# Four products of zeros behind each batch of a graph sweep on TensorE

## The chip, the cores and the metric

The kernel runs on one core of a Trainium2 chip. Its engines are TensorE (PE in the profile; its weight loads stand apart as PEld), VectorE (DVE), ScalarE (ACT), GpSimd (POOL) and SyncE (SP), which each work through their own instructions in order and meet at semaphores. The metric is the device time in microseconds of one execution, the median of several runs. Here and below "us" is microseconds.

## The reference

A node table `x` of 50,000 x 64, and 50,000 edges sorted by destination, go through two graph layers. In the first, a normed and rectified `h` is passed three times over the edges, and the mean of the four tables is added to `x`:

```python
h = relu(layernorm(x))
deg = segment_sum(edge_weight, dst); dinv = where(deg > 0, rsqrt(deg), 0)
w = dinv[src] * edge_weight * dinv[dst]
y = h; out = h / 4
for _ in range(3):                       # the three sweeps
    y = segment_sum(y[src] * w[:, None], dst, num_segments=N)
    out = out + y / 4
x = x + out
```

The second layer works on `relu(layernorm(x))`: for each edge a score from two dense layers over the source row, 16 edge features and the destination row, a softmax over the edges of one source, a weighted sum of the destination rows, and a gated (GRU) update of each node that has edges.

## The kernel before, in words

Nodes and edges are cut into 392 tiles of 128 (`NT`). Since the edges are sorted by destination, the edges of one tile fall into few node tiles; a list of 784 steps, each a pair of an edge tile and a node tile, covers them all. Seven steps are a batch (`B`), so a sweep has 112 batches (`NQ`), and eight tiles are a chunk (`GC`), 49 of them.

One sweep is a pipeline over four engines:

- POOL gathers the source rows of each edge tile from a table in DRAM with one indirect DMA (the helper's line L517), 392 in a sweep, into a ring of four chunks. Before chunk c it waits until the batches that read chunk c-4 are done (`s.done`); behind the gathers of chunk c it waits for those of chunk c-1 to land and signals `s.landed` (L572, for the last chunk L574).
- DVE writes for each step a 128 x 128 matrix that has the edge's weight where the edge's destination is the column's node (L1380, seven in a batch), into one of four buffers. It waits for batch q-4 to be done before it writes batch q. In sweeps 0 and 1 it also sorts the edges by source, and in sweep 2 it makes the sum over the tables (L1390 to L1394) and the second norm (L1408 to L1426).
- PE takes for a batch the places of its seven steps from a table into registers (two loads, L872 and L874), waits for the matrices, the gathered rows and free PSUM (L876 to L878), and makes a product of zeros that opens a node chunk (L879), the seven f32 products of 64 columns (L881; each is two passes, so 14 records) and a product of zeros that closes it and signals `s.done` (L883). Node chunk g adds up in PSUM bank g % 4; L879 and L883 write to bank 4 where nothing is opened or closed. Twice for each of seven stages of the sort PE also turns a 128 x 512 block into bank 6 (L905, four transposes).
- ACT scales a finished node chunk out of PSUM (L672) and stores it to the next sweep's table (L675), from which POOL gathers in the next sweep, once all of it is stored.

An exchange stage (L927 to L931 on PE) with the same batches follows, and then the attention stage over 56 batches (L945 to L976 on PE). The order of everything is the order in which each engine's instructions are written; there is no planner. The sweeps' batches on PE are a loop on the chip, four batches to a turn, with the sort's transposes between loops. `zeros_b` is a 128 x 128 bf16 tile of zeros. Bank 7 is used before the sweeps, and in the attention stage after them.

Of the kernel before, what the change touches and what calls it, by code (L numbers as in the profile page):

```python
# [13 lines left out]
P = 128  # L14
# [44 lines left out]
def build(nc, x, src, dst, edge_attr, edge_weight, W_att1, b_att1, W_att2, b_att2, W_lin, b_lin,  # L59
          W_ih, b_ih, W_hh, b_hh, out):  # L60
    with ExitStack() as ctx:
        def sb(name, shape, dt=F32):
            return ctx.enter_context(nc.sbuf_tensor(name, shape, dt))
# [149 lines left out]
        ps = [psum[:, k * 512:(k + 1) * 512] for k in range(8)]  # L213
# [6 lines left out]
        int_r = [w_stage[0:1, 0:STEPS].bitcast(I32), tl[0:1, 784:784 + STEPS].bitcast(I32)]  # L220
        tops = lst[:, 0:3 * NQ]
        zeros_b = sb("zeros_b", [P, P // 2]).bitcast(BF16)[:, :]
        steps_t = scr[0:1, 2 * NT:2 * NT + ROW * NQ].bitcast(I32)
        done_t = lst[0:1, 2048:2048 + 3 * P].bitcast(I32)
        row_t = scr[0:1, NT:NT + 3 * NQ]
# [133 lines left out]
        def _(sp):  # L359
# [106 lines left out]
            def for_batch(q, m):  # L466

                if q >= 4:
                    sp.wait_ge(ex_hot, q - 3)
                sp.dma_start(relb[m], rel_flat[q:q + 1, :].to_broadcast([P, B * P])).then_inc(ex_rel[m], 16)  # L470
                if q >= 3:
                    sp.wait_ge(ex_done, q - 2)
                if q >= 2:
                    sp.wait_ge(ex_h[(q - 2) % 4], 16 * ((q - 2) // 4 + 1))
                elif q == 0:
                    sp.wait_ge(ex_h0, 16)
                    sp.wait_ge(n_x, NC)
                _, at_h2 = nc.values_load_multi_w_load_instructions(steps_t[0:1, ROW * q + 22:ROW * q + 23], engines=(SPE,), min_val=0,
                                                                    max_val=IDLE + GW, skip_runtime_bounds_check_because=COUNTED)
                _, row = nc.values_load_multi_w_load_instructions(steps_t[0:1, ROW * q + 21:ROW * q + 22], engines=(SPE,), min_val=0,  # L480
                                                                  max_val=NP - GC * P, skip_runtime_bounds_check_because=COUNTED)
                sp.dma_start(ring_h[:, bass.ds(at_h2[0], GW)],
                             t_h2[bass.ds(row[0], GC * P), :].rearrange("(p i) f -> p (i f)", i=GC)).then_inc(ex_h[m], 16)
# [31 lines left out]
        def _(pool):  # L515
# [34 lines left out]
            for k in range(3):  # L550
                s = SW[k]
                for m in range(4):
                    if k == 0:
                        pool.wait_ge(y_first[m], 16 * (12 + int(m == 0)))
                    else:
                        pool.wait_ge(SW[k - 1].s[m], 16 * (12 + int(m == 0)) + 1)
                pool.sem_inc(order, 1)
                for c in range(NC):
                    m = c % 4
                    if c >= 4:  # L560
                        if m == 0:
                            _, ws = nc.values_load_multi_w_load_instructions(done_t[0:1, P + c - 4:P + c], engines=(POOLE,),
                                                                             min_val=1, max_val=NQ, skip_runtime_bounds_check_because=COUNTED)
                        pool.wait_ge(s.done, ws[m] & 127)
                        pool.sem_inc(order, 1)
                    for i in range(GC):
                        gather(ring[:, (m * GC + i) * D:(m * GC + i + 1) * D], t_y[k], srct_i[:, c * GC + i:c * GC + i + 1], NP - 1, s.g[m])
                    if c == 3 and k == 0:
                        pool.wait_ge(tables, 2)
                    if c:  # L570
                        pool.wait_ge(s.g[(c - 1) % 4], 16 * GC * ((c - 1) // 4 + 1))
                        pool.sem_inc(s.landed, 1)  # L572
                pool.wait_ge(s.g[(NC - 1) % 4], 16 * GC * ((NC - 1) // 4 + 1))
                pool.sem_inc(s.landed, 1)  # L574
# [212 lines left out]
        def _(pe):  # L787
            T = nc.tensor
# [31 lines left out]
            for c in range(4):  # L820
                pe.wait_ge(lists_ready, c + 1)
                for n, rows_k in enumerate((dq_f, dq_i, ew_r)):
                    for h in range(2):
                        mm = T.matmul(ps[2 * n + h][:, 0:NT], rows_k[:, c * P:(c + 1) * P], sel[c][:, h * NT:(h + 1) * NT],
                                      start=c == 0, stop=c == 3)
# [40 lines left out]
            def sweep(k, first, end):  # L866

                s = SW[k]
                with pe.Fori(first // 4, end // 4) as u:
                    for m in range(4):  # L870
                        t = 4 * u + m
                        _, off = nc.values_load_multi_w_load_instructions(steps_t[0:1, bass.ds(ROW * t, 2 * B + 2)], engines=(PEE,),  # L872
                                                                          min_val=0, max_val=IDLE, skip_runtime_bounds_check_because=COUNTED)
                        _, ws = nc.values_load_multi_w_load_instructions(steps_t[0:1, bass.ds(ROW * t + 16, 2)], engines=(PEE,),  # L874
                                                                         min_val=1, max_val=GC * NC + GC, skip_runtime_bounds_check_because=COUNTED)
                        pe.wait_ge(s.hot, B * t + B)  # L876
                        pe.wait_ge(s.landed, ws[0] & 511)
                        pe.wait_ge(s.out, ws[1] & 511)  # L878
                        T.matmul(acc[:, bass.ds(off[2 * B], D)], zeros_b, zeros_b[:, 0:D], start=True, stop=False)  # L879
                        for i in range(B):  # L880
                            T.matmul(acc[:, bass.ds(off[B + i], D)], hotf[m][:, i * P:(i + 1) * P],  # L881
                                     ring_w[:, bass.ds(off[i], D)], start=False, stop=False)
                        T.matmul(acc[:, bass.ds(off[2 * B + 1], D)], zeros_b, zeros_b[:, 0:D], start=False,  # L883
                                 stop=True).then_inc(s.done, 1)

            def begin():

                T.matmul(acc[:, 0:D], zeros_b, zeros_b[:, 0:D], start=True, stop=False)
# [6 lines left out]
            for k in range(3):  # L895
                pe.wait_ge(SW[k].out, 4 * GC)
                if k:
                    pe.wait_ge(SW[k - 1].out, GC * (NC + 4))
                begin()
                at_batch = 0  # L900
                while at_batch < NQ:
                    while j < len(plan) and plan[j] == k * NQ + at_batch:
                        asked()
                        for c in range(4):
                            mm = T.transpose(psC[:, c * P:(c + 1) * P], sx[j % 2][:, c * P:(c + 1) * P], ident[:, :])  # L905
                        mm.then_inc(given, 1)
                        j += 1
                    end = min(plan[j] - k * NQ, NQ) if j < len(plan) else NQ
                    sweep(k, at_batch, end)
                    at_batch = end  # L910
                finish()
# [5 lines left out]
            with pe.Fori(0, NQ // 4) as u:  # L917
                for m in range(4):
                    t = 4 * u + m
                    _, off = nc.values_load_multi_w_load_instructions(steps_t[0:1, bass.ds(ROW * t, 2 * B + 2)], engines=(PEE,),  # L920
                                                                      min_val=0, max_val=IDLE, skip_runtime_bounds_check_because=COUNTED)
                    _, ends = nc.values_load_multi_w_load_instructions(steps_t[0:1, bass.ds(ROW * t + 18, 3)], engines=(PEE,),
                                                                       min_val=0, max_val=IDLE, skip_runtime_bounds_check_because=COUNTED)
# [762 lines left out]
```

## Time and profile before

| | |
|---|---|
| runs | 3465.71 us median of 3 (3465.1 to 3469.53) |
| profiled execution | 3462.72 us, span of the trace 3460.9 us, TensorE clock 0.595 on average |
| PE | 2327.8 us busy, 67% |
| POOL | 2342.2 us busy, 68% |
| DVE | 2213.7 us busy, 64% |
| ACT | 1018.3 us busy, 29% |
| DMA | 305.39 MB, mean 88 GB/s |

The profiled execution is 3.0 us below the median of the runs. A busy share says how long an engine had work, averaged over stages that differ; it does not say which engine the others wait for. PEclk is the granted TensorE clock: 0.50 is 1.2 GHz and 1.00 is 2.4 GHz. The first matmul of the sweeps stands at 294.56 us, the end of the last at 1848.84 us; the exchange follows up to about 2390 us, the attention from 2405 us on.

### The profile page before, as it was taken

The numbers are of one execution on the slowest core, as the hardware profiler recorded it, in microseconds if no ns is written. First come the engines' busy times: TensorE is split into PE (matmuls) and PEld (weight loads), VectorE is DVE, ScalarE is ACT, GpSimd is POOL, SyncE is SP. The second block draws the span as 40 slices with busy tenths as digits, with TensorE's granted clock in tenths as the row PEclk, the third lists the DMA queues.
The fourth block names the chain that finished last, engine by engine and source line by source line (L and its number), as shares of the span: only waits on it lengthen the run. The fifth ranks groups of instructions, "written<-read, shape, count | busy, mean of one in ns | idle before, by whom it ended". The sixth has DMA issues, their size and how long they took to land.

```text
span 3460.9 us, 53808 instructions
## 1 busy us (share of the span) xinstructions
PE 2327.8 (67%) x11347; PEld 2071.7 (60%) x11348; DVE 2213.7 (64%) x7131; ACT 1018.3 (29%) x3720; POOL 2342.2 (68%) x2372
## 2 busy tenths in 40 slices
PE   3224777786787876767784777785766666666664
PEld 1214777775777765667673667775655555555553
DVE  6997555554555545998787662111777777777776
ACT  7870111111111111111110000001555555555553
POOL 0005777776777776777773777777677777777775
PEclk7555555555555555555555555555777788778777
DMA  7019111111111122775447997664011111011100
GB/s 159 1 72 151 52 51 53 51 53 40 53 51 53 51 58 84 211 212 143 140 145 216 261 260 196 166 162 104 22 25 24 24 24 25 23 24 25 25 23 16
DMA packets 390750, 305.39 MB, mean 88 GB/s; under 512 B 253585, under 2 KB 287886, under 8 KB 390578
## 3 DMA queue, kind: packets, MB, share of 16 engines
q1 hardware_dynamic: 243122, 176.17, 18.8%
q0 software_dynamic: 75328, 76.20, 10.3%
q10 hardware_dynamic: 72128, 51.39, 4.6%
q14 instruction: 145, 1.19, 0.1%
q8 instruction: 27, 0.44, 0.1%
HBM read 191.73 MB, written 119.67 MB: 90 GB/s over the span
## 4 chain that ended last, share of the span: by engine, by line
POOL 39%; issue 21%; PE 12%; DMA 11%; DVE 5%; SPq 1%; ACT 1%; POOLq 1%; DVEq 0%; ACTq 0%
POOL space L517 27%; POOL out_dram L521 11%; DMA space<-t_y,srct_i 6%; PE psum L929 5%; PE psum L881 5%; DMA space<-t_rel 4%; DVE space L1380 1%; DVE tl L1412 1%; DVE work L1454 0%; DVE work L1455 0%; DVE work L1453 0%; PE psum L927 0%; PE psum L976 0%; DVE big L1408 0%; PE psum L879 0%
## 5 line engine op out<-in xcount | busy, mean ns | idle before, releaser
L517 POOL DMA_INDIRECT space<-t_y,srct_i x1176 | 1157.0, 984 | 603.9 <-issue 321.8
L881 PE MATMUL psum<-space 128*128 x4704 | 1090.0, 425 | 0.0
L881 PEld LDWEIGHTS psum<-space 128*128 128x128 f32 x4704 | 1028.8, 330 | 15.6
L1380 DVE TENSOR_SCALAR space<-iota_n,drel,space 128x128 f32<-128x128 f32 x2352 | 643.5, 360 | 527.4 <-PE psum L883 519.1
L672 ACT ACTIVATE space<-psum,space 128x64 f32<-128x64 f32 x1176 | 256.6, 329 | 1359.3 <-PE psum L883 1359.2
L517 POOL DMA_INDIRECT big<-t_xr,lst x392 | 390.4, 996 | 177.2 <-issue 132.4
L521 POOL DMA_INDIRECT out_dram<-scr,lst x392 | 411.5, 1050 | 140.2 <-issue 118.2
L517 POOL DMA_INDIRECT space<-t_dst,lst x392 | 376.5, 960 | 119.5 <-issue 119.5
L929 PE MATMUL psum<-space 128*128 x1568 | 363.3, 425 | 0.0
L929 PEld LDWEIGHTS psum<-space 128*128 128x128 f32 x1568 | 342.9, 330 | 4.6
L957 PE MATMUL psum<-rhs,work 128*128 128x144 f32 x784 | 244.9, 409 | 149.5 <-ACT work L742 149.5
L879 PE MATMUL psum<-zeros_b 128*128 128x64 bf16 x336 | 78.2, 233 | 390.6 <-POOLq L572 215.3
L879 PEld LDWEIGHTS psum<-zeros_b 128*128 128x128 bf16 x336 | 35.3, 105 | 459.4 <-issue 459.4
L957 PEld LDWEIGHTS psum<-rhs,work 128*128 128x128 f32 x784 | 195.1, 295 | 163.0 <-issue 136.9
L1467 DVE TENSOR_SCALAR space<-space,node_of 128x896 f32<-128x896 bf16 x112 | 79.3, 708 | 309.0 <-DMA space<-t_rel 307.7
L976 PE MATMUL psum<-rhs_n,space 128*128 128x320 f32 x784 | 230.4, 444 | 34.9 <-ACT space L721 19.1
L1563 DVE TENSOR_TENSOR space<-psum,bias_n 128x320 f32<-128x320 f32 x392 | 190.6, 491 | 71.3 <-PE psum L976 56.1
L958 PE MATMUL psum<-rhs_e,work 113*128 113x144 f32 x784 | 230.3, 389 | 0.0
L976 PEld LDWEIGHTS psum<-rhs_n,space 128*128 128x128 f32 x784 | 144.4, 191 | 105.9 <-ACT space L721 32.6
L958 PEld LDWEIGHTS psum<-rhs_e,work 113*128 113x128 f32 x784 | 192.1, 288 | 0.0
L945 PE MATMUL psum<-ident,space 128*128 128x128 f32 x392 | 69.4, 330 | 164.9 <-DMA space<-t_dst,lst 164.9
L945 PEld LDWEIGHTS psum<-ident,space 128*128 128x128 f32 x392 | 53.6, 168 | 191.0 <-issue 178.9
(388 smaller groups left out, 2857.7 us busy)
## 6 DMA issues: line engine op xcount, KB each, us to landing
t_y<-space ACTq DMA_DIRECT2D x147, 256.0 KB, 2.3
space<-t_h SPq DMA_DIRECT2D x113, 256.0 KB, 3.1
work<-t_y SPq DMA_DIRECT2D x98, 256.0 KB
space<-t_rel SPq DMA_DIRECT2D x112, 224.0 KB
space<-t_y,srct_i POOLq DMA_INDIRECT x1176, 2.4
t_y<-space SPq DMA_DIRECT2D x49, 256.0 KB, 2.1
space<-t_y SPq DMA_DIRECT2D x49, 256.0 KB
t_h<-work SPq DMA_DIRECT2D x49, 256.0 KB, 3.5
```

What stands on the lines that cost most here:

```text
L517: pool.indirect_dma_start(out=dst_ap, out_offset=None, in_=table, in_offset=bass.IndirectOffsetOnAxis(ap=idx, axis=0)).then_inc(s, 16)
L521: pool.indirect_dma_start(out=table, out_offset=bass.IndirectOffsetOnAxis(ap=idx, axis=0), in_=src_ap, in_offset=None, bounds_check=bound, ...
L672: S.activation(Y[m][:, i * D:(i + 1) * D], acc[:, (GC * m + i) * D:(GC * m + i + 1) * D], ACT.Copy, scale=scale[:, bass.ds(c, 1)]).then_in ...
L879: T.matmul(acc[:, bass.ds(off[2 * B], D)], zeros_b, zeros_b[:, 0:D], start=True, stop=False)
L881: T.matmul(acc[:, bass.ds(off[B + i], D)], hotf[m][:, i * P:(i + 1) * P], ring_w[:, bass.ds(off[i], D)], start=False, stop=False)
L929: T.matmul(acc[:, bass.ds(off[i], D)], hotf[m][:, i * P:(i + 1) * P], ring_h[:, bass.ds(off[B + i], D)], start=False, stop=False)
L945: mm = T.transpose(psT[i // 4][:, (i % 4) * P:(i % 4 + 1) * P], G4[k][:, i * WG:i * WG + P], ident[:, :])
L957: T.matmul(o, ftS[h][:, i * P:(i + 1) * P], rhs1[:, :], start=True, stop=False)
L958: T.matmul(o, eaT[h][:, :], rhs_e[:, i * H1:(i + 1) * H1], start=False, stop=True).then_inc(at_h, 1)
L976: T.matmul(banks[i % 3][:, 0:5 * D], ftG[k % 2][:, i * P:(i + 1) * P], rhs_n[:, :], start=True, stop=True).then_inc(gr_m, 1)
L1380: v.tensor_scalar(hotf[m][:, i * P:(i + 1) * P], iota_n[:, :], drel[:, c:c + 1], wst[:, c:c + 1], ALU.is_equal, ALU.mult).then_inc(s.hot, 1)
L1563: v.tensor_tensor(gates[k % 2][:, i, :], banks[i % 3][:, 0:5 * D], bias_n[:, :], ALU.add).then_inc(gr_p, 1)
```

## The change

One view of the zero tile that repeats its 128 columns four times, and behind the product that closes a batch four products of 512 columns of those zeros, with the zero tile as weights, into PSUM bank 7, each a group of its own (start and stop). Their results are read by nothing.

```diff
@@ -220,6 +220,7 @@
         zeros_b = sb("zeros_b", [P, P // 2]).bitcast(BF16)[:, :]
+        zeros_w = zeros_b.unsqueeze(1).to_broadcast([P, 4, P])
@@ -882,6 +883,8 @@
                         T.matmul(acc[:, bass.ds(off[2 * B + 1], D)], zeros_b, zeros_b[:, 0:D], start=False,
                                  stop=True).then_inc(s.done, 1)
+                        for _ in range(4):
+                            T.matmul(ps[7][:, :], zeros_b, zeros_w, start=True, stop=True)
```

No other engine's instructions change. On PE, in the loop of a sweep, this stood between two batches before (names are output <- input; `scr` is the table of places, ISA is a register operation):

```order
L881 MATMUL psum<-space 128x64
L883 ISA
L883 MATMUL psum<-zeros_b 128x64
L872 ISA
L872 TENSOR_LOAD scr
L874 ISA
L874 TENSOR_LOAD scr
L876 ISA
L877 REGISTER_ALU
L878 REGISTER_ALU
L879 ISA
L879 MATMUL psum<-zeros_b 128x64
```

And this stands there now, where every line number behind L222 is one higher, and those behind the new products three:

```order
L882 MATMUL psum<-space 128x64
L884 ISA
L884 MATMUL psum<-zeros_b 128x64
L887 MATMUL psum<-zeros_b 128x512 x4
L873 ISA
L873 TENSOR_LOAD scr
L875 ISA
L875 TENSOR_LOAD scr
L877 ISA
L878 REGISTER_ALU
L879 REGISTER_ALU
L880 ISA
```

The four products stand behind the signal of a batch and ahead of the register loads and the three waits of the next batch. There are 112 batches in each of three sweeps, so 1344 products in all; the sort's transposes (L905 before, L908 now) too stand behind four of them.

## Rows read from the trace of the kernel before

**Rows 1.** Page, part 4: the chain that ended last, by engine and by line.
```profile
POOL 39%; issue 21%; PE 12%; DMA 11%; DVE 5%; SPq 1%; ACT 1%; POOLq 1%; DVEq 0%; ACTq 0%
```
**Rows 2.** Windows: length, PE, PEld, DVE, ACT, POOL busy (x instructions), PEclk, DMA, GB/s.
```profile
294.50:791.00 496.50, 389.23 (x1812) 361.21 (x1812) 280.32 (x971) 83.73 (x384) 368.94 (x381) 0.50 0.27 56
...
1323.00:1849.00 526.00, 386.13 (x1793) 357.76 (x1793) 442.08 (x1464) 83.87 (x385) 390.04 (x384) 0.50 0.55 162
```
**Rows 3.** Waits of POOL and PE between 300 and 790 us: us, times, longest.
```profile
POOL space L517 <- PE psum L883: 1.8, 6, 0.3
PE psum L879 <- POOLq L572: 62.2, 22, 5.6
```
**Rows 4.** Timeline of POOL: start, us, operation; gathers eight apart.
```profile
435.67 0.94 POOL L517 DMA_INDIRECT space<-t_y,srct_i  x1 [0.30 <-DMA space<-t_y,srct_i]
...
445.70 1.00 POOL L517 DMA_INDIRECT space<-t_y,srct_i  x1 [0.30 <-DMA space<-t_y,srct_i]
```
**Rows 5.** Timeline of PE: batches back to back in sweep 2.
```profile
1780.11 0.23 PE L879 MATMUL psum<-zeros_b 128*128 128x64 bf16 x1
...
1783.30 0.26 PE L883 MATMUL psum<-zeros_b 128*128 128x64 bf16 x1
1783.69 0.23 PE L879 MATMUL psum<-zeros_b 128*128 128x64 bf16 x1
```
**Rows 6.** Timeline of PE: the last batches of sweep 0.
```profile
785.26 0.26 PE L883 MATMUL psum<-zeros_b 128*128 128x64 bf16 x1
785.33 0.24 PE L879 MATMUL psum<-zeros_b 128*128 128x64 bf16 x1
788.56 0.24 PE L879 MATMUL psum<-zeros_b 128*128 128x64 bf16 x1
```
**Rows 7.** Timeline of PE in the attention stage, 144-column products.
```profile
2474.78 0.69 PE L957 MATMUL psum<-rhs,work 128*128 128x144 f32 x2
2475.26 0.69 PE L958 MATMUL psum<-rhs_e,work 113*128 113x144 f32 x2
...
2476.06 0.41 PE L958 MATMUL psum<-rhs_e,work 113*128 113x144 f32 x2
2476.31 0.41 PE L957 MATMUL psum<-rhs,work 128*128 128x144 f32 x2
```
**Rows 8.** By source line: ns min/median/max of bf16 products of 3 and 64 columns.
```profile
L842 PE MATMUL psum<-space x784: 165/166/189, 106.0 to 217.4; 128*128 128x3 bf16 x196
L879 PE MATMUL psum<-zeros_b x336: 230/233/262, 294.6 to 1845.4; 128*128 128x64 bf16 x168
```
**Rows 9.** Timeline of PE: starts of the sweeps, and the end of each.
```profile
294.56 0.23 PE L879 MATMUL psum<-zeros_b 128*128 128x64 bf16 x1 [13.10 <-DVE space L1380]
791.74 0.26 PE L883 MATMUL psum<-zeros_b 128*128 128x64 bf16 x1
808.13 0.23 PE L879 MATMUL psum<-zeros_b 128*128 128x64 bf16 x1 [13.35 <-POOLq L572]
1307.48 0.26 PE L883 MATMUL psum<-zeros_b 128*128 128x64 bf16 x1
1323.82 0.23 PE L879 MATMUL psum<-zeros_b 128*128 128x64 bf16 x1 [13.29 <-POOLq L572]
1848.58 0.26 PE L883 MATMUL psum<-zeros_b 128*128 128x64 bf16 x1
```
**Rows 10.** Timeline of PE: four transposes of the sort, one of 14 such groups.
```profile
593.41 1.09 PE L905 MATMUL psum<-ident,work 128*128 128x128 f32 x4
```
**Rows 11.** Windows of PE: length, busy (x records), PEclk, DMA share, GB/s.
```profile
1779.50:1791.00 11.50, 10.84 (x52) 0.50 0.37 110
2439.00:2444.00 5.00, 4.63 (x19) 0.50 0.01 2
2444.00:2449.00 5.00, 4.65 (x26) 0.88 0.03 6
2452.00:2455.30 3.30, 0.00 (x0) 1.00 0.05 13
```

## Prediction

> **What bounds the kernel now.** I read the chain of waits first: POOL holds 39% of it and "issue" 21%, PE only 12% [rows 1], though PE and POOL are busy for nearly the same share. The chain alone doesn't say what PE may cost, so next come the windows of the sweeps, of which the first and the last stand in [rows 2]. The granted clock is 0.50 in them, that is 1.2 GHz, from the first batch to the last, and PE is busy for 389 us of 496.5 and for 386 of 526. Then the waits [rows 3]: in sweep 0 the gathers wait for PE for 1.8 us in all, in pieces of 0.3 us, which is just the gap between any two gathers. PE waits for POOL's signal for 62.2 us. So POOL sets the pace of a sweep and PE follows with room to spare.
>
> How much room is the question. POOL starts a chunk of eight gathers each 10.03 us (445.70 - 435.67) [rows 4]. A sweep has 49 chunks and 112 batches, so POOL gives PE 10.03 x 49 / 112 = 4.39 us for a batch. A batch that waits for nothing takes PE 3.58 us from start to start (1783.69 - 1780.11) [rows 5]. The room is 0.81 us a batch.
>
> **What the four products cost.** They stand behind the signal of the batch, so nobody waits for them, and they write to a bank of their own. But PE goes through its work in order: the next batch's eight kinds of work stand behind them, and behind that batch wait DVE (its buffer, four batches on), ACT (a finished node chunk) and POOL (its ring slot, four chunks on). They are free as long as they fit into 0.81 us a batch.
>
> The trace has no product of 512 bf16 columns. The bounds, from the nearest rows:
> - Low: nothing at all, as if they ran inside the gap of PE's sequencer (below).
> - High: the rate of f32. Two passes of 144 columns follow each other in 0.48 us at 1.2 GHz (2475.26 - 2474.78) [rows 7], so a pass takes 240 ns, 1.67 ns or two clock ticks a column. 512 such columns are 853 ns, 3.41 us a batch.
> - Between: a bf16 product of 64 columns lasts 233 ns and one of 3 columns 166 ns [rows 8], which is 67 / 61 = 1.10 ns a column. 512 columns are 563 ns, 2.25 us a batch.
>
> Of these two the 1.10 ns are the nearer row, but it holds modelled ends. A bf16 element has half the bytes of an f32 one, and half of two ticks is one tick, 0.83 ns, closer to 1.10 than to 1.67. I take one tick: 512 / 1.2 = 427 ns, 1.71 us a batch at 1.2 GHz. (The Trainium skill, "TensorE: Matmul & The Clock Gate", section "Back-to-back issue gap", gives N / 1.2 ns for a matmul on the slow clock; by that page the estimate is 427 ns too. No run here shows it yet.)
>
> 1.71 us is more than twice the room. At 1.2 GHz PE becomes the bound of all three sweeps.
>
> **The length of a batch then.** From its L879 to its L883 are 3.19 us (1783.30 - 1780.11) [rows 5]. Behind L883 come 0.39 us until the next L879, with no wait in the row: that is the register loads and waits of PE's own sequencer. Where these are done early, at the end of sweep 0, the next L879 follows 0.07 us behind L883, and a batch takes 3.23 us (788.56 - 785.33) [rows 6]. The new products give the sequencer 1.71 us more to run ahead, so I take the short gap: 3.23 + 1.71 = 4.94, and 0.06 for loading the zero weights once more ahead of the first, 5.0 us. If nothing of the gap were hidden it would be 3.58 + 1.71 = 5.29 us.
>
> **Sum at 1.2 GHz.** PE's part of the sweeps lasts now 497.4, 499.6 and 525.0 us (from each first L879 to 0.26 us behind the last L883's start) [rows 9], 1522 in all. With PE as the bound it is 3 x 112 x 5.0 = 1680. The sort's 14 groups of transposes, 6 in sweep 0 and 8 in sweep 1, which lie in PE's idle time now, add their 0.93 us each (1.09 less the overlap of the ends) [rows 10], 13 us. 1693 - 1522 = +171 us. What stands between the sweeps stays: ACT's last copy, the store, POOL's restart and the 13.1 to 13.4 us that PE waits for the first rows [rows 9] don't depend on PE's pace, and the four products of a sweep's last batch run beside them. DVE needs in sweep 2 442 us for 112 batches [rows 2], 3.9 us each, so at 5.0 us it is still not the bound, and four buffers carry its uneven work. The exchange and the attention have no new instruction. Profiled execution: 3462.7 + 171 = 3634; the median of the runs was 3.0 above it: 3637 us.
>
> With 4.94 us a batch the sum is 3617, with 5.29 it is 3734, with 1.10 ns a column (5.54 us) 3818, with the f32 rate (6.7 us) about 4208, and with the low bound 0.
>
> **Whether the clock stays at 1.2 GHz** decides over all of this. In 11.5 us of sweep 2 PE was busy for 10.84 with 64-column products one behind the other, and the clock stayed at 0.50 [rows 11]. In the attention stage it rises: PE runs 144-column products without a break from 2439.4, and at 2445 the clock is up; another run goes up at 2475.9, where the pairs go from 0.48 to 0.25 us [rows 7]. All rises that I looked at come within an unbroken run of products of 144 columns or more. The new batch is 3.2 us of 64-column products and 1.7 us of wide ones, and no row shows such a mixture. I take it that the clock stays down, since the greater part of each batch is of the kind that never raised it.
>
> **Rivals.**
> 1. The clock rises and the sweeps hold their time. At 2.4 GHz a pass and a zero product take half (0.245 against 0.48 us for two) [rows 7], so a batch is about 1.6 + 0.86 us of array work; the sequencer with its loads, not the array, then gives the pace, not over 3.6 to 4.0 us, under POOL's 4.39. POOL keeps the pace and the time stays within some us of 3466. For it: when up, the clock outlasts a pause of 3.3 us (2452 to 2455.3 at 1.00) [rows 11], and at such a pace PE pauses for only 1 to 2 us in a chunk. Against it: the rows above. The Trainium skill says in "TensorE: Matmul & The Clock Gate", section "What's actually happening": "the default state is throttled, and activity releases the throttle." By that rule zeros are activity and the time would be this rival's; the trace agrees for the attention stage, and in the sweeps PE's 64-column products at 94% busy have not released it. Chance 0.25.
> 2. The clock goes up and down within the sweeps: some batches of 5.0 us, some under 4.39. Half the loss gives 3466 + 85 = 3550, anything from 3480 to 3610 is possible. For it: the attention stage does so in each batch. Chance 0.14.
> 3. Faster: the clock is up at the ends of the sweeps, where POOL is done and waits for PE. There three batches lie behind the last landing, and exposed is the last one, 3.2 us; at 2.4 GHz it is some 1.6 us shorter, in three sweeps 5 us, and with a raised clock at the start of the exchange perhaps 8: 3458. It needs rival 1 and a sequencer that has its registers ready. It decides only if the products behind the last but one batches don't eat it. Chance 0.04.
> 4. The products don't cost what they seem: near the low bound, they fit into 0.81 us, and nothing changes, 3466, at a clock of 0.50. Chance 0.02.
>
> **How the numbers follow.** The forecast, 1.2 GHz and PE as the bound, has 0.55. Its own range is 3605 to 3740: the short gap below, the unhidden gap above. The whole range has to reach down over rivals 2, 1 and 4, to 3461; above I stop at 3720, which leaves out the dearer column prices, about 0.08, as below 3461 about 0.05. No change is within 0.2%, 7 us, which is what a measurement of this kernel can tell. Slower: 0.55 and 0.14 and a few hundredths of rival 1 where the clock drops now and then: 0.71. Same: 0.24. Faster: 0.05.
>
> **What would show it.** In the windows of the sweeps PEclk 0.50 (forecast) or near 1 (rival 1), or between (rival 2). Two L879 starts 5.0 us apart in a row of batches, with L881's 14 passes still in 3.2 us. A group of 1344 products of 512 columns with starts 0.43 us apart. POOL's gathers waiting for the batch's closing product, some 1.4 us a chunk on average, (5.0 - 4.39) x 112 / 49, where they waited for nothing. PE's waits for POOL and DVE gone but for the sweeps' starts. PE's part of a sweep 560 to 570 us. The prediction is wrong if the clock in the sweeps is up, if the gathers still follow each other without a wait, or if sweep 2 grows by much more than the 35 us that 560 against 525 make.

## The result, and the profile after

The changed kernel takes 3475.5 us, median of 20 runs (3468.1 to 3480.3), against 3466.3 us for the kernel before in as many (3462.0 to 3472.7). The ratio is 1.0025, 95% interval 1.0019 to 1.0031: 9 us slower, where 171 were forecast. The profiled execution took 3473.6 us, 10.9 more than that of before.

The three sweeps in the profile after, by windows that answer to [rows 2] (length, busy time of PE, PEld, DVE, ACT and POOL with their instructions, PEclk, DMA share, GB/s):

```profile
294.50:791.00 496.50, 383.06 (x2233) 283.35 (x2233) 279.66 (x966) 84.01 (x384) 372.44 (x381) 0.81 0.28 56
808.00:1308.00 500.00, 389.86 (x2234) 291.53 (x2234) 260.77 (x912) 83.87 (x384) 374.87 (x385) 0.81 0.19 51
1323.00:1849.00 526.00, 401.93 (x2198) 300.36 (x2199) 434.53 (x1430) 82.73 (x379) 396.24 (x389) 0.75 0.56 161
```

PEclk is the third number from the end: 0.81, 0.81 and 0.75 where it was 0.50 in all three. The zero products do raise the clock, for half to three fifths of the time. PE has more to do and is busy for no longer than before: 383 us against 389 in the first window.

At the start of sweep 1 the timeline of PE shows one level and then the other (start, length in us, line, tiles, shape, count; L882 is the old L881, L884 the old L883, L880 the old L879):

```profile
815.80 0.26 PE L880 MATMUL psum<-zeros_b 128*128 128x64 bf16 x1
815.87 3.23 PE L882 MATMUL psum<-space 128*128 x14
818.89 0.26 PE L884 MATMUL psum<-zeros_b 128*128 128x64 bf16 x1
818.96 1.90 PE L887 MATMUL psum<-zeros_b 128*128 128x512 bf16 x4
820.82 0.23 PE L880 MATMUL psum<-zeros_b 128*128 128x64 bf16 x1
...
854.62 0.19 PE L880 MATMUL psum<-zeros_b 128*128 128x64 bf16 x1
854.67 1.77 PE L882 MATMUL psum<-space 128*128 x14
856.28 0.19 PE L884 MATMUL psum<-zeros_b 128*128 128x64 bf16 x1
856.30 1.03 PE L887 MATMUL psum<-zeros_b 128*128 128x512 bf16 x4
858.22 0.20 PE L880 MATMUL psum<-zeros_b 128*128 128x64 bf16 x1 [0.89 <-ACT space L673]
```

At 1.2 GHz a batch takes 820.82 - 815.80 = 5.02 us, close to the 5.0 of the forecast. At 2.4 GHz the seven steps last 1.77 us in place of 3.23 and the four zero products 1.03 in place of 1.90; PE then waits again for others. Two windows of PE show the change (length, busy, PEclk, DMA share, GB/s):

```profile
846.00:851.00 5.00, 5.00 (x22) 0.50 0.26 79
851.00:856.00 5.00, 5.00 (x38) 0.86 0.11 26
```

What PE did before the clock rose was eight batches of seven steps and four zero products and four transposes of the sort; from 811 to 851 us it paused for 0.25 us in all. The waits of POOL between 300 and 790 us, which answer to the first of [rows 3]:

```profile
POOL space L518 <- issue: 102.7, 337, 0.3
POOL space L518 <- DMA space<-t_y,srct_i: 11.9, 39, 0.3
POOL space L518 <- PE psum L884: 0.3, 1, 0.3
```

No gather waits for PE beyond the 0.3 us that lie between any two of them. POOL still sets the pace, and yet a sweep is longer. The gathers themselves are: their busy time in the three sweeps (the windows hold all 392 of each), first before, then after:

```profile
279.00:780.00 501.00, 380.73 (x392) 0.50 0.30 57
796.00:1295.00 499.00, 378.16 (x392) 0.50 0.19 52
1312.00:1830.00 518.00, 398.12 (x392) 0.50 0.54 158
```

```profile
279.00:784.00 505.00, 383.81 (x392) 0.80 0.30 57
799.00:1301.00 502.00, 381.48 (x392) 0.80 0.19 52
1319.00:1838.00 519.00, 399.07 (x392) 0.76 0.55 158
```

3.1 + 3.3 + 1.0 = 7.4 us of the 10.9 are in the length of gathers that nobody touched. So two things had to be explained: why the 171 us didn't come, and where these few come from.

### The profile page after: what moved, and what is told of

Same layout as the page of the kernel before. It is cut to its first block, busy times and chain, and to the rows that moved or that the text cites. A ratio compares the mean times of both kernels' runs of the same rounds, so it can differ in the third digit from the quotient of the medians.

```text
span 3471.8 us, 56496 instructions
## 1 busy us (share of the span) xinstructions
PE 2360.1 (68%) x12691; PEld 1882.0 (54%) x12692; DVE 2213.8 (64%) x7131; ACT 1019.3 (29%) x3720; POOL 2350.6 (68%) x2372
## 4 chain that ended last, share of the span: by engine, by line
POOL 52%; issue 24%; DMA 8%; PE 3%; DVE 2%; POOLq 1%; ACT 1%; DVEq 0%; SPq 0%
POOL space L518 30%; POOL big L518 11%; POOL out_dram L522 11%; DMA space<-t_y,srct_i 7%; PE psum L882 1%; PE psum L887 0%; PE psum L979 0%; DVE tl L1415 0%; DMA space<-t_y 0%; DVE space L1383 0%; POOLq L563 0%; PE psum L960 0%; DMA t_xr<-big 0%; PE psum L961 0%; DVE big L1411 0%
## 5 line engine op out<-in xcount | busy, mean ns | idle before, releaser
L518 POOL DMA_INDIRECT space<-t_y,srct_i x1176 | 1164.4, 990 | 604.8 <-issue 325.5
L1383 DVE TENSOR_SCALAR space<-iota_n,drel,space 128x128 f32<-128x128 f32 x2352 | 642.6, 360 | 526.5 <-PE psum L884 517.9
L882 PE MATMUL psum<-space 128*128 x4704 | 767.0, 329 | 0.0
L882 PEld LDWEIGHTS psum<-space 128*128 128x128 f32 x4704 | 722.8, 241 | 36.6 <-issue 21.8
L887 PE MATMUL psum<-zeros_b 128*128 128x512 bf16 x1344 | 445.1, 465 | 0.0
L932 PE MATMUL psum<-space 128*128 x1568 | 363.4, 425 | 0.1
L932 PEld LDWEIGHTS psum<-space 128*128 128x128 f32 x1568 | 342.9, 330 | 4.8 <-issue 0.2
L880 PE MATMUL psum<-zeros_b 128*128 128x64 bf16 x336 | 74.3, 221 | 374.4 <-POOLq L573 201.4
L880 PEld LDWEIGHTS psum<-zeros_b 128*128 128x128 bf16 x336 | 37.1, 110 | 522.7 <-issue 521.5
L887 PEld LDWEIGHTS psum<-zeros_b 128*128 128x128 bf16 x1344 | 128.8, 114 | 114.8 <-issue 62.1
```

The costliest lines, as they stand in the source:

```text
L518: pool.indirect_dma_start(out=dst_ap, out_offset=None, in_=table, in_offset=bass.IndirectOffsetOnAxis(ap=idx, axis=0)).then_inc(s, 16)
L887: T.matmul(ps[7][:, :], zeros_b, zeros_w, start=True, stop=True)
L932: T.matmul(acc[:, bass.ds(off[i], D)], hotf[m][:, i * P:(i + 1) * P], ring_h[:, bass.ds(off[B + i], D)], start=False, stop=False)
L1383: v.tensor_scalar(hotf[m][:, i * P:(i + 1) * P], iota_n[:, :], drel[:, c:c + 1], wst[:, c:c + 1], ALU.is_equal, ALU.mult).then_inc(s.hot, 1)
```

## The experiments

**Is it the clock that saved the change?** Theory A says that my sum holds at 1.2 GHz and that the raised clock undid it. Theory B says that PE's time behind a batch is hidden by something else. In the first run the filler, the work behind each batch, has the same length but is of narrow products (f32, with the identity matrix in place of zeros):

```diff
-                        for _ in range(4):
-                            T.matmul(ps[7][:, :], zeros_b, zeros_w, start=True, stop=True)
+                        for _ in range(4):
+                            T.matmul(ps[7][:, 0:D], ident[:, :], ident[:, 0:D], start=True, stop=True)
```

> In place of the four zero products stand four f32 products of 64 columns (eight passes) into bank 7, whose results nothing reads: the same 1.71 us of PE at 1.2 GHz, but of the kind that never raised the clock. Theory A (my sum was right for a clock of 1.2 GHz, and the raised clock is what saved the four zero products): PEclk 0.50 in all sweeps, batches 4.9 to 5.0 us apart, gathers that wait for PE, 3637 us give or take 20. Theory B (the array's time behind a batch is hidden by something that my account lacks): 3466 to 3480 us whatever the clock.

It took 3617.3 us, ratio 1.0436 (1.0420 to 1.0452), 151 us slower. The first sweep's window, and POOL's wait for PE between 300 us and the end of sweep 1:

```profile
294.50:791.00 496.50, 493.12 (x2407) 491.98 (x2408) 250.74 (x869) 75.26 (x344) 352.44 (x360) 0.50 0.28 52
```

```profile
POOL space L518 <- PE psum L884: 82.3, 47, 6.1
```

The clock is at 0.50, PE is busy for 493 of 496.5 us, and now the gathers do wait for it. Batches stand 4.91 us apart:

```profile
563.23 0.26 PE L880 MATMUL psum<-zeros_b 128*128 128x64 bf16 x1
563.30 3.23 PE L882 MATMUL psum<-space 128*128 x14
566.32 0.26 PE L884 MATMUL psum<-zeros_b 128*128 128x64 bf16 x1
566.39 1.95 PE L887 MATMUL psum<-ident 128*128 128x64 f32 x8
568.14 0.26 PE L880 MATMUL psum<-zeros_b 128*128 128x64 bf16 x1
```

3 x 112 x 4.91 + 13 - 1522 = +141 by the prediction's own sum; measured are 151. Theory B is out: the sum holds for the clock that it assumed, and the short gap with it.

**How many zero products?** Only the number changes, to three, two and eight (`range(3)`, `range(2)`, `range(8)`).

> Three zero products instead of four: 1.28 us a batch at 1.2 GHz, 3.23 + 1.28 + 0.06 = 4.57 us against POOL's 4.39. Theory A: if three are too little to raise the clock, PEclk is 0.50 and PE is the bound by 0.18 us a batch, 3 x 112 x 4.57 + 13 - 1522 = +27 us, 3493: slower than with four. If the clock goes up at times as with four, 3470 to 3478. Theory B: between two and four, 3466 to 3476 us.

> Two zero products: 3.23 + 0.85 + 0.06 = 4.14 us a batch, under POOL's 4.39 even at 1.2 GHz. Theory A: PEclk 0.50, gathers without a wait, 3466 to 3470 us. Theory C (each zero product costs the sweeps something by itself, some 2 us of the 9 a piece, by the memory or by PE's sequencer): 3470 to 3472 us.

> Eight zero products: 6.7 us a batch at 1.2 GHz, 1.6 + 1.7 + 0.2 = 3.5 us at 2.4 GHz. Theory A: the clock is up for nearly all of the sweeps, PEclk above 0.9, POOL keeps the pace, 3466 to 3485 us; wherever the clock falls the sweep loses 2.3 us a batch. Theory C: twice the 9 us of four products, about 3484 us. Theory B: as C.

| zero products | time, us | ratio to before (95%) | PEclk in the three sweeps | busy time of the 1176 gathers, us |
|---|---|---|---|---|
| none | 3466.7 | | 0.50 0.50 0.50 | 1157.0 |
| two | 3482.9 | 1.0049 (1.0035 to 1.0062) | 0.51 0.53 0.50 | 1168.8 |
| three | 3522.8 | 1.0165 (1.0149 to 1.0180) | 0.53 0.53 0.50 | 1208.2 |
| four | 3475.5 | 1.0025 (1.0019 to 1.0031) | 0.81 0.81 0.75 | 1164.4 |
| eight | 3477.8 | 1.0034 (1.0021 to 1.0048) | 0.91 0.90 0.89 | 1170.7 |

(Four stands with its own runs of before, whose median was 3466.3. The sums of the last column are those of one profiled execution each.) The time isn't monotonic: three products cost 56 us, four 9. Three leave the clock down and four don't, which theory A had. But three were to cost 27 us at most and took 56, and two, which take 4.09 us a batch and fit under POOL's 4.39, were to cost nothing and took 16. Both have their loss in the last column: with three, 51 of the 56 us. And there no gather waits for PE: with three, between 300 and 800 us, such waits are 0.6 us in all. So A is right about the clock and leaves out what the change still costs. Theory C, a price for each zero product by itself, is out: eight cost 11 us, not 18, and three cost more than eight.

In the timeline of the run with three, gathers of POOL and the work of DVE beside them:

```profile
564.95 1.88 DVE L1383 TENSOR_SCALAR space<-iota_n,drel,space 128x128 f32<-128x128 f32 x7 [1.91 <-PE psum L884]
565.41 0.96 POOL L518 DMA_INDIRECT space<-t_y,srct_i  x1 [0.31 <-issue]
566.67 1.65 POOL L518 DMA_INDIRECT space<-t_y,srct_i  x1 [0.30 <-issue]
566.75 0.42 DVE L1294 TENSOR_TENSOR work<-work 128x256 f32<-128x256 f32 x1
567.08 0.42 DVE L1295 TENSOR_TENSOR work<-work 128x256 f32<-128x256 f32 x1
568.62 0.94 POOL L518 DMA_INDIRECT space<-t_y,srct_i  x1 [0.30 <-issue]
569.38 1.89 DVE L1383 TENSOR_SCALAR space<-iota_n,drel,space 128x128 f32<-128x128 f32 x7 [1.88 <-PE psum L884]
569.87 0.94 POOL L518 DMA_INDIRECT space<-t_y,srct_i  x1 [0.30 <-DMA space<-t_y,srct_i]
571.12 1.63 POOL L518 DMA_INDIRECT space<-t_y,srct_i  x1 [0.30 <-issue]
571.17 0.42 DVE L1294 TENSOR_TENSOR work<-work 128x256 f32<-128x256 f32 x1
```

L1294 and L1295 are the two halves of a compare of the sort (L1291 and L1292 before). A gather that begins just ahead of a compare lasts 1.63 to 1.65 us in place of 0.94. In the kernel before, the compare here begins 0.46 us into a gather, and the gather lasts its 0.94:

```profile
571.20 0.94 POOL L517 DMA_INDIRECT space<-t_y,srct_i  x1 [0.30 <-issue]
571.66 0.41 DVE L1291 TENSOR_TENSOR work<-work 128x256 f32<-128x256 f32 x1
```

I counted all compares by where they begin: within the first 0.1 us of a gather begin 7 before, 17 with two zero products, 52 with three and 13 with four; these gathers are on average 0.51 to 0.67 us longer than 0.944, and those into which a compare begins later at most 0.1 us. 52 x 0.67 is some 35 us, and the 7 of before make 4, so these collisions carry some 31 of the 51 us. (They aren't the only kind: a compare that begins in the 0.25 us ahead of a gather lengthens it too, in the same four kernels on average by 0.18 to 0.45 us.) With three, PE's batch takes 4.43 us by its rows:

```profile
557.06 0.26 PE L880 MATMUL psum<-zeros_b 128*128 128x64 bf16 x1
561.49 0.26 PE L880 MATMUL psum<-zeros_b 128*128 128x64 bf16 x1
```

That alone is no loss, since 3 x 112 x 4.43 = 1488 us is less than the 1522 of before. But DVE's compare follows its batch at a fixed distance, and three gathers of 1.25 us from start to start and one delay of 0.69 come to 4.44 us, nearly the same. So the two can stay in step: 44 of the 52 compares begin 0.04 to 0.08 us behind the start of their gather, and half of them come 4.43 us or three times that behind the one before, as the two in the rows above. The page "SBUF — State Buffer" of the Trainium skill says in its section "Who interferes with whom" that a DVE instruction with two inputs in SBUF contends with a GpSimd instruction that reads SBUF. The compares are of that kind and L1383 isn't, and for these two the trace agrees: through L1383 alone the gathers pass at 0.009 us over 0.944. For other operations the number of inputs doesn't decide: L1283 (L1286 after), with two inputs, begins within 0.1 us of a gather 18 times in the kernels with none, two, three, four and eight, and lengthens none of them, while L1281 (L1284), with one, does so 19 times and lengthens 14 of them by 0.31 to 0.37 us.

**Do the collisions carry the rest?** Theory D says yes; theory E, that PE's own length costs it through the ring. If D is right the loss goes when the compares go. The base and the kernels with three and four lose them. The edges so stay unsorted for the attention stage, and nothing is scattered at its end, where unsorted edges would write one row twice:

```diff
             def compare(bit):
+                return
...
-                link(v.tensor_tensor(fix_i[:, :], col(C_X0), col(C_X1), ALU.add))
-                link(v.tensor_copy(scat_i[:, 0:J], td))
+                link(v.memset(fix_i[:, :], int(OOB)))
+                link(v.memset(scat_i[:, 0:J], int(OOB)))
```

> The kernel before, without the compares of the sort (the two DVE operations with two inputs each); the edges stay unsorted for the attention stage, and nothing is scattered at its end. It is the base for the next two runs. Theory D (a gather that starts together with such a DVE operation is held up by some 0.65 us, and the zero products change how often that happens): the gathers of sweeps 0 and 1 lose most of their 18.8 us above 0.944 us each; 3450 us give or take 8. Theory E (what the zero products cost is PE's own length, through the ring): the gathers' durations have nothing to do with the compares and stay, 3460 to 3467 us.

> The same without compares, with three zero products behind each batch. Theory D: in sweeps 0 and 1 the gathers last no longer than in the run with no zero products, so the 38 us that three products added to their durations there are gone; what is left is PE's 4.43 us a batch in place of 4.39, up to 5 us a sweep, and sweep 2's 13 us, so 15 to 28 us above the run with none. Theory E: 50 to 56 us above it, as with the compares.

> The same without compares, with four zero products. Theory D: 2 to 5 us above the run with none, and PEclk 0.75 to 0.85 in the sweeps as before. Theory E: the same 9 us above it as with the compares, or more.

> The kernel before without the sort's compares (edges unsorted, nothing scattered), once more and with more rounds, as the base for the next run: 3445 us give or take 3.

> The same with four zero products, once more. Theory D (the 9 us are gathers that collide with the compares): 0 to 3 us above the run with none. Theory E (PE's own length at the slow clock costs it): 7 to 11 us above it.

| zero products | with compares, above none | without compares, us | above none |
|---|---|---|---|
| none | | 3445.1, again 3448.3 | |
| three | 56 | 3461.2 | 16.1 |
| four | 9 | 3446.8, again 3450.3 | 1.7, again 2.0 |

The gathers' busy time in the three sweeps, first without compares and zero products, then without compares and with three:

```profile
278.00:774.00 496.00, 375.42 (x392) 0.50 0.30 58
790.00:1285.00 495.00, 374.73 (x392) 0.50 0.19 52
1302.00:1834.00 532.00, 398.65 (x392) 0.50 0.55 162
```

```profile
279.00:775.00 496.00, 374.74 (x392) 0.55 0.30 58
790.00:1283.00 493.00, 372.75 (x392) 0.56 0.19 52
1302.00:1834.00 532.00, 411.69 (x392) 0.50 0.53 153
```

Without compares three zero products no longer lengthen a gather in sweeps 0 and 1. Sweep 2 has no compares but DVE's sum over the tables and its second norm, which these kernels keep; there the gathers still take 411.7 us against 398.7 without zero products, 13 of the 16 us. So theory D stands for the sort's compares, and E, by which the loss would have stayed 50 to 56 us, is out: PE has the same work with the compares and without.

The traces name the operation behind the 13 us too. It is the first addition of the second norm (L1408 before, L1405 here), which has two inputs. A row pair of sweep 2, without compares and with three zero products:

```profile
1668.66 1.58 POOL L518 DMA_INDIRECT space<-t_y,srct_i  x1 [0.30 <-issue]
1668.74 0.69 DVE L1405 TENSOR_TENSOR big<-big,space 128x512 f32<-128x512 f32 x1
```

It is executed 49 times; 23 of them begin within the first 0.1 us of a gather, and these gathers are 14.6 us longer in all; with neither compares nor zero products it is 2, and 1.3 us. With the compares it is 2 before (1.2 us) and 21 with three (13.3 us). The operations of the sum lengthen gathers as well, but by the same 18 us in every one of these kernels. This is a count; no run left the addition out.

The base without compares kept theory D's time (3450 us give or take 8) but not its reason in full: the gathers of sweeps 0 and 1 were to lose most of their 18.8 us above 0.944 each and lost 8.7. Of the 17.3 us between the two profiled executions (3460.9 and 3443.6 us) 8.8 are gone by the end of the sweeps; the rest lies behind them, where nothing is scattered. So only differences between kernels without compares are read here.

For four products the intervals of the single ratios (0.9922 to 0.9955 and 0.9920 to 0.9953 in the first pair, 0.9934 to 0.9962 and 0.9930 to 0.9957 in the second) overlap: 2 us is within what these runs tell from none, and both pairs agree that it isn't 9.

**Zeros, or any wide product?** The filler is two f32 products of 256 columns of the identity matrix, 1.71 us at 1.2 GHz as well:

```diff
-                        for _ in range(4):
-                            T.matmul(ps[7][:, :], zeros_b, zeros_w, start=True, stop=True)
+        ident_w = ident[:, :].unsqueeze(1).to_broadcast([P, 2, P])
...
+                        for _ in range(2):
+                            T.matmul(ps[7][:, 0:2 * P], ident[:, :], ident_w, start=True, stop=True)
```

> All compares stand. In place of four zero products of 512 bf16 columns stand two f32 products of 256 columns of the identity matrix (four passes, two ticks a column: 1.71 us at 1.2 GHz too) into bank 7, read by nothing. If the clock rises because PE streams columns for 1.7 us without a break, whatever their type and values: PEclk 0.75 to 0.85 in the sweeps and 3470 to 3480 us. If it takes bf16: PEclk 0.50 and 3617 us as with the 64-column f32 products. If zeros count for less than other data, the clock is higher than with zeros.

It took 3534.8 us, ratio 1.0195 (1.0175 to 1.0216). The three windows of PE (length, busy, PEclk, DMA share, GB/s):

```profile
294.50:791.00 496.50, 461.59 (x2214) 0.66 0.27 56
808.00:1308.00 500.00, 454.37 (x2170) 0.65 0.19 51
1323.00:1849.00 526.00, 508.13 (x2024) 0.50 0.51 149
```

The second of the three readings is out, since the clock does rise without bf16 in sweeps 0 and 1; the first is only half right, since it rose less often and in sweep 2 not at all; the third was to give a higher clock, and it is lower. In sweep 2 each batch takes 5.01 us and PE's part 567.4 us, from its first L880 at 1348.51 to 0.26 us behind the start of its last L884 at 1915.61: what the prediction had for each sweep, 560 to 570. Why this filler raises the clock less often stays open: it differs from the zero products in its type, its 256 columns for 512 and its values at once, and no run changed one alone.

## Why the prediction went wrong, by its steps

**POOL sets the pace of a sweep, and PE has 0.81 us of room a batch.** Right. After the change the gathers between 300 and 790 us wait 0.3 us for PE, where they waited 1.8 [rows 3]. With the narrow f32 filler the room is used up, and 47 waits make 82.3 us.

**A zero product takes 427 ns at 1.2 GHz.** Right. With eight of them 3.39 us lie between the start of the first and the next L880 (820.29 - 816.90), 424 ns each:

```profile
816.90 3.60 PE L887 MATMUL psum<-zeros_b 128*128 128x512 bf16 x8
820.29 0.26 PE L880 MATMUL psum<-zeros_b 128*128 128x64 bf16 x1
820.36 2.46 PE L882 MATMUL psum<-space 128*128 x14
```

The third row is 2.46 us long in place of 3.23 because the clock rises within it.

**The short gap, and 5.0 us for a batch.** Right in size: 5.02 in the rows above, 4.91 with the narrow filler, 5.01 with the two wide f32 products. But its terms were in part lucky. With three zero products the same sum gives 3.23 + 1.28 + 0.06 = 4.57, and 4.43 were measured (561.49 - 557.06): a batch's own part is nearer 3.16 than 3.23, and no row shows the 0.06 for the weights. With four, too, 3.16 us lie between the opening and the first zero product (818.96 - 815.80), and then 1.86 to the next opening, 0.15 more than the products themselves. The terms err both ways, and the errors cancel.

**The sum of +171 us.** Right for a program whose clock stays at 1.2 GHz: the run that has this is 151 us slower, and by the sum with its own 4.91 us 141.

**Whether the clock stays at 1.2 GHz.** This is the step that failed. I took it from the fact that the greater part of a batch, 3.2 of 4.9 us, is of a kind that never raised it in the kernel before. That says nothing about the mixture: four zero products behind the seven steps gave 0.81 in sweep 0, three gave 0.53 and eight 0.91. No row of before held such a mixture, as the prediction says itself, so 0.55 was too much to put on one side of it. The rule from the Trainium skill, page "TensorE: Matmul & The Clock Gate", section "What's actually happening", that the throttled state is the default and activity releases it, which the prediction weighed and put aside, is borne out by the trace for zeros too: 0.81, 0.81 and 0.75. With the narrow f32 filler PE was busy for 493 of 496.5 us and the clock stayed at 0.50.

**Rival 2 had the mechanism and not the price.** The clock goes up and down in the sweeps, as it said, and that was to cost half of the 171 us. It costs nearly nothing, for what PE loses at 1.2 GHz is short: eight batches of 5.02 us from 811 to 851 us put it 8 x (5.02 - 4.39) = 5.0 us behind POOL's pace. It is the longest such stretch of the three sweeps. The ring of four chunks, 40 us of POOL's work, holds that (in none of the sweeps is more than one pause of 0.3 us put down to a wait of POOL for PE), and at 2.4 GHz PE makes it up again: there the seven steps and the four products take 2.8 us (1.77 + 1.03) against POOL's 4.39. A loss that comes in pieces and is made up between them isn't a share of the loss that would come without a break. Rival 1's time, 3466 us, was near for that reason, though its condition, a clock that stays up, wasn't met.

**"Within some us of 3466" was not the same either.** The 9 us are outside 0.2% and clear of the measurement (1.0019 to 1.0031). The prediction took a gather's length as fixed, 0.94 us and 0.30 between two, and so no rival had a loss in it with POOL never waiting. From the first L880 of a sweep to 0.26 us behind the start of the last L884, PE's part is now 499.6, 504.0 and 526.3 us, for 497.4, 499.6 and 525.0 [rows 9]: 7.9 us more, and the gathers' own busy time is 7.4 us more. Of these 7.4 the collisions within the first 0.1 us make 6: 13 compares for 7 (4.2 us) and 5 additions of the norm for 2 (1.9 us). The remaining 3.0 of the profiled 10.9 lie outside the sweeps, 2.5 of them behind the last; one execution of each doesn't tell them from chance.

**Rival 3, shorter ends of the sweeps,** does not show in the sum. From the end of a sweep's last gather to the start of its last closing product pass 11.6, 14.5 and 19.2 us, before 12.5, 13.4 and 18.8: only sweep 0 ends sooner, by 0.9 us. **Rival 4,** products nearly for free at a clock of 0.50, is out by their 424 ns.

**Two products were to be free,** said the expectation for that run, since 4.09 us fit under 4.39. They fit, and cost 16 us: the same step, a gather's fixed length, failed again.

What stays open: why POOL's gathers and DVE's compares happen to meet 13 times with four products and 7 times with none (7 against 17, 52 and 13 is what was counted in single executions, no law); why L1283, with two inputs, lengthens no gather that it begins with; and why the clock rises less often with the two wide f32 products.

## What to carry to other kernels

Work that is added to an engine beside the critical path has two prices when that engine has two clocks; price both, and ask whether the time lost at the lower one comes in pieces that the buffers hold. If the mixture that would raise the clock has no row in the trace, give neither side much more than half, and time the same length of a kind of work that leaves the clock down: that separates the array's time from the clock in one run. And when the engine that sets the pace never waits and is still slower, look at the mean length of its own operations: another engine's operations may have moved onto their starts.

## What the runs showed of the hardware

- Products of zeros raise the clock of TensorE: PEclk 0.50 without them, 0.91 in sweep 0 with eight a batch, where the mean zero product takes 414 ns in place of the 465 ns with four.
- With three zero products a batch the three sweeps stand at 0.53, 0.53 and 0.50, with four at 0.81, 0.81 and 0.75. Two f32 products of 256 columns, as long at 1.2 GHz as four zero products, give 0.66, 0.65 and 0.50, four f32 products of 64 columns, which are eight passes, 0.50.
- An indirect gather of POOL takes 0.94 us, and 1.57 to 1.66 when a compare of the sort begins within 0.1 us behind its start (51 of the 52 with three zero products), 1.58 with the addition of the second norm; when a compare begins later, at most 0.1 us more, and through L1383 alone 0.009 us. The number of inputs alone doesn't decide: see L1283 and L1281 above.
- One engine's pace can lock the two in step: with three zero products 52 of 136 compares begin so, with none 7.
